# Adjacency loads split over two DMA queues, x conversion reordered, weight transposes moved to tiles 6 and 7

### What is the reference?

```python
q = (x[sub] @ Wq.T + bq).reshape(-1, 8, 64)        # sub, obj: 10,000 index pairs
k = (x[obj] @ Wk.T + bk).reshape(-1, 8, 64)
att = ((q * k).sum(-1) / 8).T
scores = zeros((8, n, n)).at[:, sub, obj].set(att)
scores = where(adj == 0, -inf, scores)             # adj: 2048 x 2048, about 0.2% ones and the diagonal
scores = scores.at[:, di, di].set(1e-07)
factor = softmax(scores, axis=2).sum(axis=0) / 8
out = layernorm(x + factor @ x)
```

### What was edited?

Each tile's adjacency is loaded in halves: quarters 0 and 1 by the queue of SyncE (SP), 2 and 3 by ScalarE's (ACT). Before, only tiles 0 and 1 were shared so. Of the eight pieces of x, 1, 4 and 7 go to ScalarE's queue. ScalarE now copies the high half of the next piece before the low half of the previous odd one, and VectorE takes piece 1's difference before its share of tile 1's casts. The weights are loaded in the tile loop, at tiles 1 and 3, the biases at tile 5. The transposes of the weights, two groups in each of tiles 4 to 7 before, are four groups in each of tiles 6 and 7, at column steps 1, 3, 5 and 7; ScalarE's copies of them stand behind the cast of a later tile instead of ahead of it. A group from the third on waits, as before, until ScalarE has copied out the buffer that it writes.

```diff
--- before.py
+++ after.py
@@ -255,20 +255,24 @@
             queue.dma_start(adjf[R * a:R * (a + 1), t % AB, :, :],
                             adj_tiles[t, :, :, AW * a:AW * (a + 1)]).then_inc(S[f"adj_in{t % AB}"], 16)
 
+        def load_half(queue, t, half):
+
+            if t >= AB:
+                queue.wait_ge(S["cast_a"], t - AB + 1)
+                queue.wait_ge(S["cast_d"], min(t - AB + 1, 2))
+            for a in range(2 * half, 2 * half + 2):
+                load_quarter(queue, t, a)
+
+        def load_x(queue, i):
+            queue.dma_start(xs[:, i * XG:(i + 1) * XG, :],
+                            x_tiles[:, i * XG:(i + 1) * XG, :]).then_inc(S[f"x_in{i}"], 16)
+
         block = ctx.enter_context(nc.Block())
 
         @block.sync
         def _(sp):
             def load_adj(t):
-                if t >= AB:
-                    sp.wait_ge(S["cast_a"], t - AB + 1)
-                    sp.wait_ge(S["cast_d"], min(t - AB + 1, 2))
-                for a in range(A):
-                    load_quarter(sp, t, a)
-
-            def load_x(i):
-                sp.dma_start(xs[:, i * XG:(i + 1) * XG, :],
-                             x_tiles[:, i * XG:(i + 1) * XG, :]).then_inc(S[f"x_in{i}"], 16)
+                load_half(sp, t, 0)
 
             def store_sums(t):
                 sp.wait_ge(S["y_done"], t + OG)
@@ -280,24 +284,31 @@
 
             sp.dma_start(pr[:, 0:EW, :], pairs[0:P * EW, :].rearrange("(p c) w -> p c w", p=P))\
                 .then_inc(S["pairs_in"], 16)
-            for t in range(2):
-                for a in range(2):
-                    load_quarter(sp, t, a)
-                load_x(t)
-            for i in range(2, XP):
-                load_x(i)
+            load_adj(0)
+            load_x(sp, 0)
+            load_adj(1)
+            for i in (2, 3, 5, 6):
+                load_x(sp, i)
             load_adj(2)
             sp.wait_ge(S["last_zeroed"], 1)
             sp.dma_start(pr[0:EL, EW, :], pairs[P * EW:E, :]).then_inc(S["last_pairs_in"], 16)
             load_adj(3)
-            for w, src in enumerate((Wq, Wk)):
-                sp.dma_start(wraw[:, w, :, :], src.rearrange("(o p) i -> p o i", p=P)).then_inc(S["w_in"], 16)
-            for w, src in enumerate((bq, bk)):
-                sp.dma_start(bias[:, w, :], src.partition_broadcast(P)).then_inc(S["bias_in"], 16)
             load_adj(4)
+
+            def load_weights(w):
+                sp.dma_start(wraw[:, w, :, :], (Wq, Wk)[w].rearrange("(o p) i -> p o i", p=P)).then_inc(S["w_in"], 16)
+
+            def load_biases():
+                for w, src in enumerate((bq, bk)):
+                    sp.dma_start(bias[:, w, :], src.partition_broadcast(P)).then_inc(S["bias_in"], 16)
+
             for t in range(T):
                 if t + 5 < T:
                     load_adj(t + 5)
+                if t in (1, 3):
+                    load_weights(t // 2)
+                if t == 5:
+                    load_biases()
                 if t == T - 2:
                     sp.wait_ge(S["count_done"], len(BATCH))
                     sp.dma_start(count_dram.rearrange("(p t) o -> p (t o)", p=P), count[:, :])\
@@ -413,9 +424,12 @@
         @block.scalar
         def _(act_e):
             a = nc.scalar
-            for t in range(2):
-                for q in range(2, A):
-                    load_quarter(act_e, t, q)
+            load_half(act_e, 0, 1)
+            load_x(act_e, 1)
+            load_half(act_e, 1, 1)
+            load_x(act_e, 4)
+            load_x(act_e, 7)
+            load_half(act_e, 2, 1)
             act_e.wait_ge(S["const_dve"], 1)
             a.activation(plain_e0[:, :], self_col[:, :], ACT.Exp, scale=-1.0).then_inc(S["plain_done"], 1)
             a.activation(junk[:, 0:1], self_col[:, :], ACT.Copy).then_inc(S["g_act_norm_done"], 1)
@@ -470,22 +484,28 @@
 
             cast(0, (0, 1))
             high_x(0)
+            high_x(1)
             cast(1, (0, 1))
-            for i in range(1, XP, 2):
+            for i in range(2, XP, 2):
                 high_x(i)
-                low_x(i)
-                if i + 1 < XP:
-                    high_x(i + 1)
+                low_x(i - 1)
+                high_x(i + 1)
+            load_half(act_e, 3, 1)
+            low_x(XP - 1)
+            load_half(act_e, 4, 1)
             cast(2, range(A))
             cast(3, range(A))
+            load_half(act_e, 5, 1)
 
             for t in range(T):
-                if 4 <= t < 4 + HT:
-                    copy_weights(2 * (t - 4))
-                    copy_weights(2 * (t - 4) + 1)
                 if 0 < t and t + 3 < T:
                     cast(t + 3, range(A))
+                if t in (6, 7):
+                    for n in range(HT):
+                        copy_weights(HT * (t - 6) + n)
                 std_of(t)
+                if 0 < t and t + 5 < T:
+                    load_half(act_e, t + 5, 1)
                 normalise(t)
 
             for w in range(2):
@@ -667,8 +687,8 @@
                         hook()
                     if t % OG == 0 and c == 4:
                         fold_parts(t // OG)
-                    if 4 <= t < 4 + HT and c in (2, 5):
-                        transpose_weights(2 * (t - 4) + (c == 5))
+                    if t in (6, 7) and c % 2 == 1:
+                        transpose_weights(HT * (t - 6) + c // 2)
                     high(t, c)
                     ins = low(t, c)
                 ins.then_inc(S["mm_done"], 1)
@@ -974,9 +994,10 @@
             cast(0, (2, 3))
             transpose_mask(0)
             low_difference(0)
+            low_difference(1)
             cast(1, (2, 3))
             transpose_mask(1)
-            for i in range(1, XP):
+            for i in range(2, XP):
                 low_difference(i)
             last_keys()
             dve.wait_ge(S["plain_done"], 1)
```

### What did one profiled run look like?

The page is one execution under the profiler, slowest core; times in us unless marked ns, Lnnn a source line. Parts: engine busy times, 40 slices in busy tenths (PEclk is TensorE's granted clock), DMA queues, the critical chain, the costliest instruction groups (busy, mean ns, idle before and its releaser), DMA issues.

```text
span 193.8 us, 2256 instructions
## 1 busy us (share of the span) xinstructions
PE 141.7 (73%) x683; PEld 66.4 (34%) x683; DVE 116.9 (60%) x310; ACT 76.9 (40%) x185; POOL 88.4 (46%) x103
## 2 busy tenths in 40 slices
PE   0042987489999999999999999964999579333200
PEld 0000432134455555554444444422464234032000
DVE  2497666975965837739648747848964701655500
ACT  3244555966676284473563464221010060003010
POOL 7687888777777777777777400000004110000020
PEclk9999999969999999999999999999799957955555
DMA  6999999999999999959779933022002530000000
GB/s 175 296 285 400 295 222 283 374 218 228 239 301 259 310 254 258 265 127 264 198 185 249 278 100 132 23 118 98 0 5 77 179 124 0 0 0 0 7 10 3
DMA packets 18384, 33.15 MB, mean 171 GB/s; under 512 B 4468, under 2 KB 4596, under 8 KB 18368
## 3 DMA queue, kind: packets, MB, share of 16 engines
q1 hardware_dynamic: 14912, 31.03, 57.7%
q0 software_dynamic: 2880, 0.88, 2.7%
q10 hardware_dynamic: 576, 1.05, 1.7%
HBM read 24.50 MB, written 8.66 MB: 171 GB/s over the span
## 4 chain that ended last, share of the span: by engine, by line
PE 62%; DVE 20%; ACT 5%; DMA 4%; issue 3%; SPq 1%; POOL 0%; POOLq 0%; DVEq 0%
PE ps L535 25%; PE ps L541 25%; DVE area L967 5%; DMA xs<-in_x_dram 4%; PE ea L611 3%; DVE maskT L776 3%; ACT xh L425 2%; PE eb L611 2%; ACT xl L430 2%; DVE yy L802 1%; DVE stats L805 1%; PE eb L630 1%; PE ea L580 1%; PE eb L566 1%; PE ea L566 1%
## 5 line engine op out<-in xcount | busy, mean ns | idle before, releaser
L325 POOL DMA_INDIRECT adjv<-in_adj_dram,key_i x79 | 80.1, 1014 | 24.5 <-issue 24.5
L535 PE MATMUL ps<-xh,maskT 128*128 128x512 f16 x256 | 79.4, 393 | 16.1 <-ACT xh L425 12.7
L541 PE MATMUL ps<-xl,maskT 128*128 128x512 f16 x256 | 79.1, 392 | 5.6 <-ACT xl L430 3.1
L438 ACT ACTIVATE mask<-adjf 128x512 f16<-128x512 f32 x60 | 36.9, 617 | 8.9 <-DMA adjf<-in_adj_dram 8.9
L535 PEld LDWEIGHTS ps<-xh,maskT 128*128 128x128 f16 x256 | 25.3, 103 | 43.9 <-issue 13.9
L541 PEld LDWEIGHTS ps<-xl,maskT 128*128 128x128 bf16 x256 | 25.1, 100 | 39.8 <-ACT xl L430 5.0
L776 DVE STREAM_TRANSPOSE maskT<-mask 128x1024 f32<-128x1024 f32 x16 | 32.4, 2024 | 0.2
L802 DVE SCALAR_TENSOR_TENSOR yy<-xs,kx,ps 128x512 f32<-128x512 f32 x16 | 12.0, 747 | 25.9 <-PE ps L541 25.4
L451 ACT ACTIVATE yb<-yy,shift,rstd 128x512 f32<-128x512 f32 x16 | 13.0, 814 | 29.0 <-DVE shift L812 29.0
L325 POOL DMA_INDIRECT g<-in_x_dram,si x2 | 2.0, 982 | 38.9 <-DVE cols L841 38.6
L445 ACT ACTIVATE std<-mv 128x1 f32<-128x1 f32 x16 | 3.2, 200 | 32.8 <-DVE mv L807 32.8
(11 more groups left out here) (173 smaller groups left out, 109.7 us busy)
## 6 DMA issues: line engine op xcount, KB each, us to landing
adjf<-in_adj_dram SPq DMA_DIRECT2D x60, 256.0 KB, 8.5
xs<-in_x_dram SPq DMA_DIRECT2D x8, 512.0 KB, 12.6
out_dram<-yb SPq DMA_DIRECT2D x16, 256.0 KB, 2.6
y_dram<-yy SPq DMA_DIRECT2D x8, 512.0 KB, 6.5
adjv<-in_adj_dram,key_i POOLq DMA_INDIRECT x79
adjf<-in_adj_dram ACTq DMA_DIRECT2D x4, 256.0 KB, 5.8
yy<-in_L_gnn_Wq_dram SPq DMA_DIRECT2D x1, 1024.0 KB, 16.7
yy<-in_L_gnn_Wk_dram SPq DMA_DIRECT2D x1, 1024.0 KB, 18.3
```

What stands on the lines that cost most here:

```text
L325: pool.indirect_dma_start(out=out_, out_offset=None, in_=table, in_offset=bass.IndirectOffsetOnAxis(ap=index, axis=0)).then_inc(S[done], 16)
L438: ins = a.activation(mask[:, t % MB, q, :], adjf[:, t % AB, q, :], ACT.Copy, accum_out=parts[:, t, q:q + 1])
L535: ins = mm(ps[t % PB][:, :], maskT[:, t % MB, c, :, b], xh[:, 2 * c + b, :], start=(c == 0 and b == 0), stop=False)
L541: ins = mm(ps[t % PB][:, :], maskB[:, t % MB, c, :, b], xl[:, 2 * c + b, :], start=False, stop=(c == C - 1 and b == 1))
```

### How long did it take before?

| what | value |
|---|---|
| time, median of 3 runs | 195.57 us (194.48 to 197.56) |
| profiled execution: time, span | 195.52 us, 193.8 us |
| TensorE busy | 141.7 us, 73% of the span |
| VectorE, ScalarE, GpSimd busy | 116.9, 76.9, 88.4 us |
| mean granted TensorE clock | 0.90 |
| chain that ended last | TensorE 62%, VectorE 20%, ScalarE 5%, DMA 4% |
| DMA traffic | 33.15 MB, mean 171 GB/s |
| adjacency quarter on the SP queue, 256 KB | 8.5 us from issue to landing |
| x piece on the SP queue, 512 KB | 12.6 us from issue to landing |

### What did the forecast say?

The prediction took the kernel to be bound by the conversion of x at the start, then by an always busy TensorE. Its sum was 195.6 - 4.5 + 6.6 + 2 = 199.7 us, range 195.5 to 202.5.

### Did it help?

Slower: a run takes 5.0% more time than it did.

The changed kernel takes 205.53 us (median of 4 runs, 205.03 to 205.86) against 196.17 us for the kernel before in the same comparison: a ratio of 1.0505, 95% interval 1.0424 to 1.0586. The prediction was 199.7 us with a range of 195.5 to 202.5: the direction was right, the size was not.

A forecast was written before the change was run, and what follows sets the result against it.

The forecast's parts named there:

- The two waits: Tiles 6 and 7: TensorE stands 3.3 us in each, at the third weight transposes, for ScalarE's copy; +6.6 us.
- The fall of the clock behind them: After the stalls in tiles 6 and 7: two falls to the lower clock make +3 us; +2 us expected.
- The opening: Conversion of x at the start: high copies one piece ahead gain 5.5 us over three pairs; net -4.5 us.
- The split queues: At the start: adjacency halves moved to ScalarE's queue, two issued before the third tile's casts, give back about 1 us.

### Why the prediction had the direction right and the size wrong

**The main cause of the loss is one order of statements on ScalarE.** The third group of weight transposes in tile 6 and in tile 7 writes a PSUM buffer that ScalarE must first copy out, and the change put that copy behind the cast of a later tile. ScalarE worked its list in order: in tile 6 the copy started at 76.61 us, as the last of the four casts ended, though the transposes that it copies had ended by 70.2. So TensorE, ready for its third group 5.3 us into the tile, started it 8.6 us into it and stood still for 3.13 us, and for 3.27 us in tile 7. With only the copies put back ahead of the cast, the kernel took 198.7 us beside 197.1 for the kernel before, and the two waits were 0.69 and 0.83 us: 7.7 of the 9.4 us of loss were gone. With the weight part alone on the kernel before it took 209.6 us. These two runs show the cause from both sides.

**The two waits: right.** The prediction let TensorE wait 3.3 us for ScalarE's late copy in each of the two tiles, worked out from the place of the normalise, the casts and the copy in an earlier tile. It came true within 0.2 us.

**The fall of the clock behind them: right, and priced a little low.** The prediction put two falls to the lower clock at 1.5 us each and counted 2 us of these 3. The granted clock was 0.79 over 8 us around the first wait, 1.2 GHz instead of 2.4 for part of it; pairs of matmuls started 0.85 us apart and not 0.43. By the starts of the pairs the first fall cost 1.4 us and the second 1.5. With matmuls whose result nobody reads put into the waits the granted clock was 1.00 throughout them, the stretch from tile 5 to tile 7 shrank by 2.9 us, and the kernel took 203.4 us beside 195.8.

**The opening: this step failed.** The new order of ScalarE's copies was to make three pairs of pieces of x 5.5 us faster, and the opening 4.5 us net of other costs; tile 2 began 0.5 us earlier. The conversion did get faster: the last low copy ended at 30.9 us and not at 34.7. But the prediction took the conversion for the opening's limit throughout, and never added up TensorE's own work. The profile before already showed how little there was to gain: behind 19.31 us, where TensorE took up piece 1's low half, it waited only 2.05 us in all for low halves, so a faster conversion could give about that unless TensorE also started earlier. In the changed kernel 29 pairs of matmuls for the first two tiles remained at 20.04 us; at 0.43 us each that is 12.5 us, and the first six ran 0.85 us apart, 2.7 us more with the change of the clock, so TensorE was busy without a gap until 35.5 us.

TensorE took up piece 1's low half 7.5 us behind its first matmul, hardly sooner than the 7.8 us of the kernel before. By the trace that is so because the new order puts the high copy of piece 2 ahead of the low copy of piece 1: that low copy's difference was ready at 15.5 us, but ScalarE, after its share of a cast, waited for piece 2 until 17.98 us, and TensorE stood idle for 3.70 us; no run put these two copies the other way round. With TensorE kept busy through that wait by such matmuls, the pairs were 0.43 us apart from 20.15 us on and tile 2 began at 36.6 us, 2.55 us earlier, which shows that the lower clock was a real part of the lost gain; the whole kernel took no less for it, 206.1 us, since the clock stayed low longer behind later waits.

With the copies put back ahead of the cast the kernel took 1.6 us more than the one before, about the 1.5 us of the two waits left in it: the rest of the change gave nothing that shows in the time, in place of 4.5 us. Its profile has tile 2 begin 1.5 us earlier than before, but the lower clock behind tile 2's wait cost 2.7 us against 1.4. With the weight part undone it took 197.7 us beside 197.1, with runs from 193.0 to 203.9, too wide a spread to tell a small gain.

A part of the comparison was luck of one profiled execution: the first matmul came at 11.56 us in the profile before and between 12.3 and 12.6 us in all six profiles since, one of them with the old opening. From the first matmul to tile 2 the old opening took 28.1 us in both profiles that have it, and the changed kernel 26.6 us: 1.5 us gained, of which the start took one back. In the three other profiles that have the new opening as it stands it took 25.6 to 26.8 us, so 1.3 to 2.5 us were gained in the opening, and not 4.5.

**The split queues: a cost of 1 us that does not show.** The prediction put about 1 us of the opening on the loads that ScalarE now issues, and no gain on the split. In the trace these issues, 0.3 to 0.8 us each at 26.37, 26.71 and 29.92 us, lie beside ScalarE's copies of x, and no copy starts later for them. In the first and second 10 us the core moved 237 and 346 GB/s before, 243 and 335 after. The Trainium skill says of loads from several engines, in DMA: Bandwidth & Descriptors, Issuing engines are not separate DMA queues, that they run on the same 16 DMA engines and interleave; these figures agree. The split was not run by itself, only together with the new order of x.

The sum nearly closes. The forecast was 4.1 us more than before, and the profiled span grew by 10.2 us, 6.1 more than forecast: 4.0 us that the opening didn't give, 0.9 us of the lower clock in tiles 6 and 7, and 0.9 us between the last tiles and the end, where a wait of 4.2 us, the same in both kernels, was followed by a longer stretch at the lower clock. That is 5.8 us; the other 0.3 are small differences that no run singles out.

### What carries over to other kernels?

When work is moved between tiles, read for each engine not only whether it has time, but what stands ahead of the piece in its list: a copy of 0.5 us that stood behind casts of 2.5 us made TensorE wait 3.1 and 3.3 us, and 0.7 and 0.8 us when it stood ahead of them. When a stage's pacemaker is made faster, add up the next engine's own work in that stage, at the clock that it will have there, before the gain is booked. Let an engine that the busiest one waits for do the short copies first, and long work that is needed only a tile later afterwards.

### What did the runs show of the hardware?

The price of an idle stretch of TensorE is not fixed. Tile 2's wait was 3.64 us in the changed kernel, 3.64 us again with the copies ahead of the cast, 3.63 us with TensorE kept busy in the opening and 3.69 us with the two later waits filled, and the pairs behind it were 0.85 us apart four, six, six and seven times: about 1.6 to 3.0 us lost for nearly the same wait. The Trainium skill says in TensorE: Matmul & The Clock Gate, Part 1, that the point where the clock rises varies by 500 ns either way, with where the work falls against a window that runs freely. These traces agree that it varies, and by more: from four pairs to seven are about 2.6 us; the window itself no run here shows. So a gain of 2.55 us in the opening could shrink to 0.7 us by the end without any new wait.

A wait of 0.69 or 0.83 us was followed by no fall: with the copies ahead of the cast the pairs stayed 0.43 us apart in tiles 6 and 7.
